# One block of attention, experts, state-space mixer and experts again: the attention's loop in another order, the choice of the sort in two parts, four row buffers in the first expert stage

## The edit

*New values in bank 5.* From tile 1 on new_values writes score_banks[3] (bank 5) instead of bank 0. It waits for the DVE to have read the first half of that tile's scores, no longer for the add of the output. The second half of the scores now waits for v_ready, that is, for ACT's copy out of bank 5.

*Order of a step.* PE: the turn of the result moves from behind the second scores to behind the next tile's first scores, the gate's product from between queries and values to before the new values. ACT: it copies one of the two banks of turned weights of group 0 and starts a step with it; the DVE keeps the other. The DVE normalises the result of tile t-2 in step t behind the second scores, where it normalised that of t-1 at the step's end. Two more tiles are written out ahead of the loop.

*Last tile.* Tile 15 has a program of its own (last_step) on PE, ACT and DVE: tile 14's output comes behind the second turn, the gate's products and turns use bank 3 and stand between the values, eight filler matmuls (stay_busy) stand ahead of the last output, and POOL makes tile 14's power before the fourth instead of behind the last weights.

*Choice in two parts.* Tiles 0 to 11 in tile 14, tiles 12 and 13 in tile 15. In the mixer both parts stand where the one stood. The table of slot starts is made in early_spots.

*Expert stage 1.* Four buffers until slot 34, from then on two, since the further two lie where the last part of the split mixer weights goes. The weights are split in other pieces: six in slots 18 to 23, two in slots 36 and 37.

```diff
-DEPTH = {"moe_a": 2, "moe_b": 4}
+DEPTH, SHALLOW_FROM = 4, 34
+def buffer_of(s, shallow):
+    if not shallow or s < SHALLOW_FROM:
+        return s % DEPTH, s // DEPTH, s - DEPTH
+    at = s % 2
+    return at, (SHALLOW_FROM - 1 - at) // DEPTH + 1 + (s - SHALLOW_FROM) // 2, s - 2
...
+    def value_bank(n):
+        return proj if isinstance(n, int) and n == 0 else score_banks[3]
...
@@ POOL, attention
                 weights_out(t, 2)
                 if load:
                     norm_power(t + 2)
+                if not front:
+                    scored.power(pool, t - 1)
                 weights_out(t, 3)
                 if front:
                     weights_out(t + 1, 0)
-                if before:
-                    scored.power(pool, t - 1)
-                if front:
+                    if before:
+                        scored.power(pool, t - 1)
                     weights_out(t + 1, 1)
...
@@ DVE, attention
+            def step(link, t, par, turn, first=False, load=True):
                 probs_out(t)
                 scores_out(t, 1, par, turn)
+                if begun(t):
+                    scored.normalise(dve, t - 2, xo)
                 sums_out(t, 2)
...
+            def last_step(link):
+                t, par, turn = TILES - 1, 1, TURNS - 1
+                probs_out(t)
+                scores_out(t, 1, par, turn)
+                scored.normalise(dve, t - 2, xo)
+                sums_out(t, 2)
+                add_input(t - 1, 1 - par, turn)
+                dve.wait_ge(added, t)
+                scored.statistics(dve, link, xo)
+                expert_rest(turn, par, 0)
+                sums_out(t, 3)
+                scored.normalise(dve, t - 1, xo)
+                scored.logits_out(dve, t - 2, small)
+                dve.wait_ge(scored.ready, t - 1)
+                sort.early_choice(link, 1)
+                expert_rest(turn, par, 1)
+                sort.early_spots(dve, link)
+                scored.logits_out(dve, t - 1, small)
+                for k in range(TOPK):
+                    last = sort.spots(0, sort.EARLY, k)
+                add_input(t, par, turn)
...
@@ ACT, attention
+            def step(t, par, turn):
+                probs_out(t, 0)
+                expert_high(turn, par, 0)
+                rows_out(t + 1)
+                exponentials(t, 2)
+                probs_out(t, 1)
+                queries_out(t + 1, 1 - par)
+                exponentials(t, 3)
+                expert_high(turn, par, 1)
+                keys_out(t + 1, 1 - par)
+                probs_out(t, 2)
                 if not (isinstance(t, int) and t < 2):
                     scored.turned_out(act, t - 2, proj)
+                probs_out(t, 3)
+                exponentials(t + 1, 0)
+                exponentials(t + 1, 1)
+                o_out(t)
+                new_values_out(t + 1, 1 - par)
...
@@ PE, attention
             def new_values(n):
-                pe.wait_ge(k_ready, n + 1)
+                if isinstance(n, int) and n == 0:
+                    pe.wait_ge(k_ready, 1)
+                else:
+                    pe.wait_ge(max_ready, 4 * n + 2)
                 pe.wait_ge(x_split, 2 * n + 2)
-                after(pe, added, n - 1)
...
+                if half == 1:
+                    pe.wait_ge(v_ready, t + 1)
                     after(pe, scored.ready, t - 2)
...
+            def last_step():
+                t = TILES - 1
+                turn_probs(t, 0)
+                scores(t, 1, 1)
+                values(t, 0)
+                turn_probs(t, 1)
+                pe.wait_ge(added, t - 1)
+                output(t - 1)
...
+                sort.early_rank(pe)
+                pe.wait_ge(scored.ready, t - 1)
+                scored.product(pe, t - 1, small)
+                stay_busy(core, bank[6], 8)
+                pe.wait_ge(added, t)
+                output(t)
...
@@ RowSort
+    CHOICES = (0, TILES - 4, TILES - 2)
+    def early_choice(self, link, part):
+        if part == 0:
+            link(self.nc.vector.memset(self.both[:, TILES], 0.0))
+        self.choose(link, self.CHOICES[part], self.CHOICES[part + 1], self.early_both)
...
@@ run_slots
+    mixer_slots = {**{18 + j: j for j in range(6)}, 36: 6, 37: 7} if shallow else {}
...
             for s in range(SLOTS):
-                if s + depth + 2 < SLOTS:
-                    gather(s + depth + 2)
+                while begun < SLOTS and (begun <= DEPTH + 1 or buffers[begun][2] <= s + 2):
+                    gather(begun)
+                    begun += 1
                 add(s)
...
             def result(s, par):
                 act.wait_ge(y_made, s + 1)
-                after(act, added, 16 * (s - depth + 1))
+                at, _, last_there = buffers[s]
+                after(act, added, 16 * (last_there + 1))
```

More of the change, by code:

```diff
@@ L908, in _ @@
             pe.wait_ge(wo_split, 2)
-            step(1, 1)
-            with pe.Fori(1, TURNS - 1) as i:
+            for t in range(1, 4):
+                step(t, t % 2)
+            with pe.Fori(2, TURNS - 1) as i:
                 for par in range(2):
```

228 lines of the change are left out of this document (107 added, 121 removed).

## The program it belongs to

```python
x = x + attention(layernorm(x), w_qkv, w_out)     # 16 heads of 32, sliding window of 128
x = x + ffn(layernorm(x), gate_w, w1, w2)         # 8 experts, top 2
x = x + mixer(layernorm(x), in_proj_w, ...)       # state-space mixer
x = x + ffn(layernorm(x), gate_w, w1, w2)         # the same weights again

def attention(x):
    scores = einsum('bhnij', qc, kc) * scale      # 128 queries, 256 keys: own and previous chunk
    probs = softmax(where(band, scores, min))
    return einsum('bhnij,bhnjd->bhnid', probs, vc) @ w_out.T

def ffn(x):
    topw, sel = top_k(softmax(x @ gate_w.T), 2); topw = topw / sum(topw)
    g, u = split(einsum('th,eoh->eto', x, w1), 2)
    return sum over the two chosen e of topw[e] * ((silu(g) * u) @ w2[e].T)
```

## Where the time went without the edit

| | us |
|---|---|
| median of 3 runs (1614.23 to 1623.17) | 1621.25 |
| the profiled execution | 1608.78 |
| its span | 1607.1 |
| PE busy in the span | 1493.9 (93%) |
| DVE, ACT, POOL busy | 923.4 (57%), 721.0 (45%), 606.0 (38%) |

### One profiled run, no edit

How to read it: one execution, slowest core, us unless ns; L and a number is a source line. 1 busy time by engine, 2 the same in 40 slices (tenths; PEclk the granted TensorE clock), 3 DMA queues, 4 the chain that set the end, 5 groups by cost and what they waited for, 6 DMA issues and landing times. The chain is left out here.

```text
span 1607.1 us, 34125 instructions
## 1 busy us (share of the span) xinstructions
PE 1493.9 (93%) x11983; PEld 1262.4 (79%) x12004; DVE 923.4 (57%) x2133; ACT 721.0 (45%) x1784; POOL 606.0 (38%) x473
## 2 busy tenths in 40 slices
PE   6999999999699999997799999999999779999996
PEld 5787887887478898895588787887887558999996
DVE  4677677776732234223687978878878762222221
ACT  3766666666222234333555644564546302333332
POOL 5655465465323334431222332233223403333342
PEclk9999999999799999998899999999999969999999
DMA  6364454463569877543001011010100138787753
GB/s 218 105 206 163 175 204 149 177 210 138 206 210 329 242 221 225 125 67 106 14 21 34 21 34 54 21 34 21 43 32 21 35 130 270 218 266 204 190 97 49
DMA packets 95917, 212.36 MB, mean 132 GB/s; under 512 B 7216, under 2 KB 7216, under 8 KB 94512
## 3 DMA queue, kind: packets, MB, share of 16 engines
q1 hardware_dynamic: 76736, 166.58, 29.7%
q0 software_dynamic: 17472, 40.90, 12.8%
q10 hardware_dynamic: 1584, 3.15, 0.5%
HBM read 136.94 MB, written 73.66 MB: 131 GB/s over the span
## 5 line engine op out<-in xcount | busy, mean ns | idle before, releaser
L1299 PE MATMUL bank<-ring,halves 128*128 x1872 | 332.0, 326 | 3.5 <-ACT halves L1139 3.5
L1299 PEld LDWEIGHTS bank<-ring,halves 128*128 128x128 f32 x1872 | 302.6, 188 | 10.6 <-issue 4.5
L499 POOL TENSOR_TENSOR arena<-arena 128x1024 f32<-128x1024 f32 x64 | 123.8, 1934 | 142.2 <-DVE arena L579 140.6
L1697 DVE SCALAR_TENSOR_TENSOR arena<-arena 128x256 f32<-128x256 f32 x240 | 128.4, 577 | 19.3 <-ACT arena L1916 16.5
L1593 POOL TENSOR_TENSOR arena<-arena 128x1024 f32<-128x1024 f32 x16 | 31.3, 1957 | 280.1 <-ACT arena L1970 240.8
L792 PE MATMUL bank<-arena 128*128 128x128 f32 x1024 | 125.0, 281 | 1.8 <-ACT arena L692 0.8
L711 ACT ACTIVATE arena<-arena 128x256 f32<-128x256 f32 x256 | 126.3, 499 | 0.0
L792 PEld LDWEIGHTS bank<-arena 128*128 128x128 f32 x1024 | 119.0, 195 | 7.7 <-issue 3.6
L1119 POOL DMA_INDIRECT out_dram<-arena x39 | 61.7, 1582 | 154.2 <-issue 90.8
L1119 POOL DMA_INDIRECT mid_rows<-arena x39 | 61.8, 1585 | 148.2 <-issue 94.3
L1139 ACT ACTIVATE halves<-bank 128x512 fp32r<-128x512 f32 x78 | 46.6, 597 | 157.2 <-PE bank L1282 157.2
(11 more groups left out here) (285 smaller groups left out, 3265.8 us busy)
## 6 DMA issues: line engine op xcount, KB each, us to landing
ring<-expert_halves SPq DMA_DIRECT2D x16, 4352.0 KB, 18.8
expert_halves<-expert_high SPq DMA_DIRECT2D x16, 1088.0 KB, 8.7
expert_halves<-expert_rest SPq DMA_DIRECT2D x16, 1088.0 KB, 10.8
arena<-in_w_dram SPq DMA_DIRECT2D x8, 1088.0 KB, 6.6
normalised_rows<-arena SPq DMA_DIRECT2D x33, 256.0 KB, 2.0
arena<-in_x_dram SPq DMA_DIRECT2D x32, 256.0 KB, 2.7
arena<-mid_rows SPq DMA_DIRECT2D x32, 256.0 KB, 2.8
w_in_raw<-in_in_w_dram SPq DMA_DIRECT2D x16, 290.0 KB, 6.6
```

The lines of the kernel that those rows point to most:

```text
L499: nc.gpsimd.tensor_tensor(held, held, spread(rinv[:, HG * g:HG * g + HG], 2, 2 * P), ALU.mult)\
L1299: last = nc.tensor.matmul(bank[1 + 2 * par + part][:, 0:INTER], rows_parts[a][:, par, k * P:k * P + P], weights(at, b, (2 * k + part) * IN ...
L1697: last = nc.vector.scalar_tensor_tensor(out=slot[:, j], in0=cin[:, c, k:k + PAIR], scalar=taps[:, c, k:k + 1], in1=slot[:, j], op0=ALU.mul ...
```

## A guess before measuring

PE, busy over 90% of the span, was taken as the bound, the attention's tail as bound by a chain over all engines. Terms -11.7 - 4.9 - 9.5 + 0.8 = -25.3 took the median 1621.25 to 1596.0 us, range 1587 to 1608.5.

## Timing with the edit

The kernel now needs 1.0% less time.

The changed kernel takes 1598.76 us in the median of 7 runs (1593.90 to 1606.55), the kernel before 1613.96 beside it (7 runs, 1609.07 to 1623.17). The ratio is 0.9899, 95% interval 0.9874 to 0.9924: faster by 1.0%, some 16 us. The forecast was 1596.0 in a range of 1587 to 1608.5. It stood on a gain of 25.3 against a median of 1621.25; seven runs put that median at 1613.96. So the time came out near because two errors met: the base was 7 us too high and the gain 9 too large. Which terms carried the gain is the question of what follows.

The account below looks back on a forecast made before the run.

Parts of the forecast that it names:

- Loop, -11.7: Attention's loop: shorter PE waits save 0.87 us a tile in tiles 2 to 14, about 0.4 in tile 1.
- Step (a): Attention's loop: new values in bank 5 no longer wait for the DVE to empty bank 0; 0.57 us a tile.
- Step (b): Attention's loop: ACT copies half the turned weights and the result's turn moves behind the next scores; 0.45 us a tile.
- Step (c): Attention's loop: with the gate's product moved, keys wait for ACT's copy of queries; 0.15 us a tile lost.
- Last tile, -4.9: Attention's last tile: last output starts 3.4 us earlier, at full clock; end falls at +29.0 instead of +33.85.
- the 6.1 from the add to the end: Attention's last tile: time from the last output's add to the end of the last logits, assumed unchanged at 6.1 us.
- First expert stage, -9.5: First expert stage: four buffers bring slots 0 to 33 from 229.52 us to the second stage's 220.05.
- the lag: First expert stage: adds of 7.7 us against PE's 6.73 lag some 12 us over twelve slots; two more buffers hold 13.5.
- Mixer, +0.8: Mixer's last pair of tiles: the choice's second part repeats four steps of about 0.2 us, uncovered; 0.8 us lost.
- The stage bound by its adds: First expert stage: four buffers fill up during the weight loads; gain about 16 us in all, 1605; chance 12%.
- the last tile's rival, that the DVE's queue decides: Attention's last tile: it gives nothing because of the DVE's queue; -20.4 in all, 1600.8 us; chance 6%.
- SP's queue: Attention's loop: later store of normalised rows delays expert weight loads, stalling PE behind ACT's rounding; slower, 1630 us; chance 6%.

Follow-up runs that it names:

- two buffers: The changed kernel with the first expert stage back at two buffers from the first slot on: 1601.72 us, ratio to before 0.9952.
- early gather: The changed kernel with gathers for slots 34 and later asked for two slots sooner in GpSimd's queue: 1598.66 us, ratio to before 0.9921.
- four buffers alone: The kernel before with only the first expert stage changed (four buffers until slot 34, mixer's splits moved): 1602.61 us, ratio to before 0.9944.
- quarter load: The changed kernel with three of four row blocks of the mixer's input weights zeroed by the DVE, not loaded: 1585.15 us, ratio to before 0.9810.

## Afterwards

### Why the prediction was right, and where it was wrong

- **Loop, -11.7.** Measured 0.71 instead of 0.87 a tile, 9.2 over 13, and 0.46 for tile 1: -9.7. Step (a), 0.57, is there as 0.60, but its reason failed: in the new order the bank has a share in tile 1 alone, and the order is enough to take the wait away. Step (b) was mis-sized: 0.33 instead of 0.45, since the turn still takes 0.59 and not the 0.47 of one with nothing to wait for; and the copy given to ACT has no share beside the moved turn. Step (c) is right, 0.16 for 0.15. The missing 0.06 is spread over the other starts.
- **Last tile, -4.9.** The output at +19.55 for +19.8, the add at +22.98 (414.19) for +22.9. These two agree partly by luck: the split ends at +18.64 for +17.7, after the slow fourth turn of weights, and the tables start at +19.11 for +17.8, so that it is they that the add waits for. From the add to the end of the logits' copy it is 7.3, not 6.1: the turn and the gate's product run at a granted clock of 0.50, 1.09 and 1.85. Against the first profile of before the term is -3.6. But there those two ran at 0.66 and 1.22, and in the other two profiles with the old last tile the logits are copied at +35.2 and +35.6 instead of +33.7. Against the mean of the three it is -4.7, and the ten profiles with the changed tail and its fillers have a mean of +30.1 (eight from +30.0 to +30.2, one +28.9, one +31.0). The size was right by a base that the one profile did not show: the step that failed is the 6.1 from the add to the end.
- **First expert stage, -9.5.** The time says -9.0 alone and about -8.7 as the difference of the changed kernel and two buffers. The profiles say less, 261.2 in the mean of ten with four buffers against 265.5 in the mean of three with two, -4.2, and the first pair nearly nothing. The step that failed is the lag: 8.02 an add, not 7.7, over eighteen slots, not twelve, 23 us and not 12. The forecast's signs, slots 0 to 33 in 220 and no wait of ACT on adds, fail with it: 223.27, and 33.5 us of waits. So stalls remain (the forecast named this as its lower bound, -6), and the reason for the gain is another one: the adds need not fall back to PE's pace once the load is over. That the hand-over at slot 34 stalls PE for 5.9 was not forecast; it costs nothing, as early gather shows. With the attention of before the lag is 19 us and ACT waits 1.5 in all: there the forecast's picture nearly holds. That -4.2 of the profiles and -8.7 of the time do not agree stays open; both scatter by several us.
- **Mixer, +0.8.** 0.75 in the first pair, 0.87 between 4.43 and 3.56. Right.
- **What had no term.** 2 to 3.5 us in the mixer, where the change moves only the choice: the DVE's late step that meets GpSimd's multiply, and the clock in the tail. With it the attention's side, -9.7, -4.7, +0.8 and about +3, is -10.6, just outside what two buffers measure, -7.7 (-10.5 to -4.8); up to 3 us are not accounted for. With -9.0 for the stage the whole is -19.6, with the profiles' -4.2 it is -14.8, and -16 is measured.
- **The rivals.** None took place. The stage bound by its adds is half true, since they do set its end; but more buffers let them go faster. Of the last tile's rival, that the DVE's queue decides, 0.3 us came true. SP's queue never held PE: the loop shows no such wait. The normalise that bears on it takes 1.24 to 1.31 in its new place, 2.11 in the old and 0.55 alone, so it ends 0.7 later than alone and not 1.5.

### What to carry to other kernels

When a chain of transfers lags behind the engine that feeds it, more buffers pay even if they fill up: ask what pace the chain takes once the cause of the lag has gone, its own or the feeder's. When several edits remove one wait, undo them one by one; here the order was enough, and the new bank and the moved copy added 0.4 us once. To know whether they would have been enough by themselves, they must also be tried alone. And a term read from a single profile can be off by a large part of itself: the last tile ended at +33.7 in one profile of the same code and at +35.2 in the next, and the stage's chain of adds ranged over 8 us in ten kernels.

### What the runs showed of the hardware

A DVE normalise of 128x512 whose recorded start lay within 0.1 us of that of a GpSimd multiply took 2.24 us instead of 0.55 (2.69 instead of 1.16 for the pair), and one that started 0.3 ahead of the multiply took 0.55, while GpSimd's step became 2.00 instead of 1.90. Which of the two happened was the same in all nine profiles with one program of the DVE, and the other in all five with other programs, though the code that meets is the same and lies 700 us behind the edits.

An accumulating indirect DMA of 128 rows followed the one before by 5.1 to 6.3 us where all DMA together moved 42 to 194 GB/s, and, apart from a few in between (5.6 to 7.7 at 207 to 309), by 8.3 to 10.2 where it moved 218 to 370. These are the four profiles of the changed kernel, four buffers alone, quarter load and before; the adds that followed PE at its 6.7 are left out.

Eight filler matmuls ahead of a stretch of matmuls kept the granted clock at 1.00 through that stretch (3.1 us instead of 4.6 at 0.62) but not beyond the 3.6 us of waiting that followed (0.50). In the profile with two buffers the fillers themselves ran at 0.56 and took 3.34 instead of 1.89, and the output behind them began 1.1 later.
